# Eight row buffers, later roundings and another order of stores in the table stages of a graph network

**Trace summary.** One profiled execution on the slowest core, in us unless ns is written; L12 is line 12 of the kernel. 1 busy time (PEld: TensorE's weight loads), 2 busy tenths in 40 slices (PEclk: granted clock), 3 DMA queues, 4 the chain that ended last, 5 costly groups with the idle time before them and its releaser, 6 DMA issues.

```text
span 4506.4 us, 73804 instructions
## 1 busy us (share of the span) xinstructions
PE 2822.3 (63%) x21596; PEld 1589.0 (35%) x21596; DVE 2001.1 (44%) x5432; ACT 704.5 (16%) x1826; POOL 3171.0 (70%) x3073
## 2 busy tenths in 40 slices
PE   1123455556554876286688888888575666666665
PEld 1011222233222433275344444444463333333332
DVE  4354677788666777553222222222452222222223
ACT  2100123344443000043000000000022000000002
POOL 3277888888888777614677777777735777777777
PEclk6556788888777999598899999999787888778886
DMA  4222243445455766415788888888646666666665
GB/s 129 82 78 77 62 113 113 140 123 151 142 154 170 247 214 193 142 48 188 247 270 270 265 268 269 269 269 266 213 139 200 191 192 195 195 193 189 195 195 185
DMA packets 507640, 815.82 MB, mean 181 GB/s; under 512 B 60759, under 2 KB 377193, under 8 KB 506378
## 3 DMA queue, kind: packets, MB, share of 16 engines
q1 hardware_dynamic: 362042, 467.29, 31.6%
q0 software_dynamic: 142336, 346.20, 25.6%
q10 hardware_dynamic: 3152, 1.06, 0.1%
HBM read 663.35 MB, written 150.96 MB: 181 GB/s over the span
## 4 chain that ended last, share of the span: by engine, by line
POOL 25%; PE 23%; issue 23%; DMA 13%; DVE 11%; DVEq 3%; ACT 1%; SPq 1%; POOLq 0%; ACTq 0%
POOL ring L749 24%; PE ps L1183 11%; DMA ring<-table,idx_now 8%; DVE area L1518 4%; DMA table<-area 3%; PE ps L1013 3%; DVE big L1381 2%; PE ps L1228 2%; PE ps L1027 2%; DVEq L1384 2%; DMA input<-area 2%; PE ps L1143 1%; PE ps L1150 1%; POOL area L799 1%; DVEq L1381 1%
## 5 line engine op out<-in xcount | busy, mean ns | idle before, releaser
L749 POOL DMA_INDIRECT ring<-table,idx_now x2688 | 2902.0, 1080 | 836.1 <-issue 775.0
L1381 DVE TENSOR_TENSOR big<-big,ps 128x32 f32 (+1 forms) x2688 | 534.1, 199 | 1874.1 <-PE ps L1013 1368.2
L1183 PE MATMUL ps<-area 128*128 128x512 f16 (+2 forms) x5292 | 1310.7, 406 | 3.8 <-ACT big L928 3.8
L1013 PE MATMUL ps<-onehot,ring 128*128 128x32 bf16 x10560 | 367.6, 179 | 1133.6 <-issue 564.0
L1013 PEld LDWEIGHTS ps<-onehot,ring 128*128 128x128 bf16 x10560 | 338.2, 98 | 1287.2 <-issue 1221.7
L1183 PEld LDWEIGHTS ps<-area 128*128 128x128 bf16 x5292 | 529.6, 105 | 612.6 <-issue 218.8
L1518 DVE TENSOR_TENSOR area<-iota_code,area 128x1024 f16<-128x1024 f16 (+4 forms) x544 | 621.4, 1203 | 63.4 <-PE ps L1027 42.4
L1027 PE MATMUL ps<-area 128*128 128x392 f16 x2112 | 506.6, 403 | 179.7 <-DVE area L1518 178.0
L865 ACT ACTIVATE idx_now<-idx_all 128x4 int32 (+3 forms) x620 | 127.6, 207 | 2872.2 <-PE ps L1013 2603.9
L878 ACT ACTIVATE big<-ps 128x392 f16<-128x392 f32 x736 | 348.5, 500 | 359.1 <-PE ps L1027 356.8
L1027 PEld LDWEIGHTS ps<-area 128*128 128x128 f16 x2112 | 228.5, 115 | 418.7 <-DVE area L1518 205.3
(11 more groups left out here) (146 smaller groups left out, 1856.5 us busy)
## 6 DMA issues: line engine op xcount, KB each, us to landing
edge_count<-big SPq DMA_DIRECT2D x23, 3136.0 KB
area<-edge_count SPq DMA_DIRECT2D x98, 736.0 KB
area<-edge_count SPq DMA_DIRECT2D x98, 704.0 KB
ring<-table,idx_now POOLq DMA_INDIRECT x2688
area<-table SPq DMA_DIRECT2D x98, 384.0 KB
big<-edge_count SPq DMA_DIRECT2D x37, 768.0 KB
ring<-input SPq DMA_DIRECT2D x98, 256.0 KB, 2.6
input<-ring SPq DMA_DIRECT2D x48, 512.0 KB, 3.7
```

The source lines that it names most:

```text
L749: pool.indirect_dma_start(out=row_of(layer, g * n + j), out_offset=None, in_=table[layer][:, :], in_offset=bass.IndirectOffsetOnAxis(ap=id ...
L1013: last = nc.tensor.matmul(to[:, m * W:(m + 1) * W], piece_of(layer, k, q, m), onehot[:, k, :], start=(q == 0), stop=(q == PIECES - 1))
L1183: last = nc.tensor.matmul(dense_ps(layer, f, k)[:, 0:(end - h) * HB].rearrange("p (h c) -> p h c", c=HB), unit_rows[b][layer][:, s, piece: ...
L1381: V.tensor_tensor(sums, sums, step, ALU.add).then_inc(s_acc[layer], 1)
```

**Starting point.**

| what | value |
|---|---|
| median of 3 runs | 4505.77 us |
| the profiled execution's own time | 4508.48 us |
| its span | 4506.4 us |
| PE busy | 2822.3 us (63%) |
| DVE busy | 2001.1 us (44%) |
| ACT busy | 704.5 us (16%) |
| POOL busy | 3171.0 us (70%) |
| mean DMA rate | 181 GB/s |
| mean granted TensorE clock | 0.811 |

**Computes.**

```python
def _sage_conv(x, src, dst, Wl, bl, Wr):
    agg = jax.ops.segment_sum(x[src], dst, num_segments=x.shape[0])
    deg = jax.ops.segment_sum(jnp.ones_like(dst, dtype=x.dtype), dst, num_segments=x.shape[0])
    mean = agg / jnp.maximum(deg, 1.0)[:, None]
    return mean @ Wl + bl + x @ Wr
...
h = jnp.maximum(_layernorm(x), 0.0)
h = _sage_conv(h, src, dst, Wl0, bl0, Wr0)      # 128 -> 256
h = jax.nn.relu(_batchnorm(h, g0, b0))
h = _sage_conv(h, src, dst, Wl1, bl1, Wr1)      # 256 -> 256
h = jax.nn.relu(_batchnorm(h, g1, b1))
return x + _sage_conv(h, src, dst, Wl2, bl2, Wr2)   # 256 -> 128
```

**Patch.** All rings of rows and remainders get eight buffers; the remainders and the first stage's ring move to other scratch memory. In the first stage SyncE queues a chunk's transposed rows ahead of its rows, in place of six chunks later; ScalarE, not VectorE, copies the transposed chunk, two chunks behind its own normalisation; GpSimd rounds `mid` two chunks late, not one, and VectorE forms `low` four chunks late, not two, in all stages. The layer norm is split: VectorE forms a group's variances ahead of its use and scales them two chunks before ScalarE needs them.

```diff
-ROW_DEPTH = 4
+ROW_DEPTH = 8
...
-        H0_REST_AT, ROWS_AT, REST_AT, RESTS = 2 * HID, 4 * HID, 16 * HID, 4
+        ROWS_AT, RESTS = 4 * HID, 8
...
+        SCALE_AT = (0, DEPTH, 3 * DEPTH)
...
             def store_h0(n, u, t):
+                store_h0T(n, u)
                 sp.wait_ge(s_low, n + 1)
                 sp.dma_start(tb0[:, ds(n * 2, 2), :],
-                             h0_rows[:, u].rearrange("p j q f -> p j (q f)")).then_inc(s_h0_out[u], 16)
-                if not isinstance(n, int) or n >= T_LAG:
-                    store_h0T(n - T_LAG, (u - T_LAG) % DEPTH)
+                             h0_rows[:, u].rearrange("p j q f -> p j (q f)")).then_inc(s_row_out[u], 16)
...
+            MID_LAG = 2
             def split_h0(n, u, t):
                 pool.wait_ge(s_h0, n * 2 + 2)
-                wait(pool, s_h0_out[u], t * 16)
+                wait(pool, s_row_out[u], t * 16)
                 pool.tensor_copy(h0_rows[:, u, :, 0, :], h0_stage[:, u, :].rearrange("p (j f) -> p j f", j=2)).then_inc(s_hi, 1)
-                if n >= 1:
-                    mid_h0(n - 1, (u - 1) % DEPTH)
+                if n >= MID_LAG:
+                    mid_h0(n - MID_LAG, (u - MID_LAG) % DEPTH)
...
+            T_BACK = 2
             def normalise(n, u, t):
...
+                if not isinstance(n, int) or n >= T_BACK:
+                    keep_h0T(n - T_BACK, (u - T_BACK) % DEPTH, t if u >= T_BACK else t - 1)
+
+            def keep_h0T(n, u, t):
+                act.wait_ge(s_h0T, n + 1)
+                wait(act, s_h0T_out[u], t * 16)
+                nc.scalar.activation(h0T_stage[:, u, :], ps[:, u, 0:CH], ACT.Copy).then_inc(s_h0ev, 1)
...
             def keep_hi(layer, made, n, u, t):
                 act.wait_ge(made, n + 1)
                 v = u % ROW_DEPTH
-                wait(act, s_row_out[v // 2], (t * (DEPTH // ROW_DEPTH) + (u // ROW_DEPTH + (layer - 1) * uses((CHUNKS + 1) // 2, v // 2, ROW_DEPTH // 2))) * 16)
+                act.wait_ge(s_row_out[v // 2], t * 16 + row_stores_before(layer, v // 2) * 16)
...
-            REST_LAG = 2
-
-            def keep_h0T(n, u, t):
+            REST_LAG = 4
+
+            def rest_h0(n, u, t):
+                wait(dve, s_low, n - (RESTS - 1))
+                dve.wait_ge(s_hi, n + 1)
+                V.tensor_tensor(h0_rest[:, u], h0_stage[:, u, :].rearrange("p (j f) -> p j f", j=2), h0_rows[:, u, :, 0, :],
+                                ALU.subtract).then_inc(s_rest, 1)
                 if not isinstance(n, int) or n >= REST_LAG:
                     low_h0(n - REST_LAG, (u - REST_LAG) % DEPTH)
-                dve.wait_ge(s_h0T, n + 1)
-                wait(dve, s_h0T_out[u], t * 16)
-                V.tensor_copy(h0T_stage[:, u, :], ps[:, u, 0:CH]).then_inc(s_h0ev, 1)
-                wait(dve, s_low, n - (REST_LAG - 1))
-                dve.wait_ge(s_hi, n + 1)
-                V.tensor_tensor(h0_rest[:, u % 2], h0_stage[:, u, :].rearrange("p (j f) -> p j f", j=2), h0_rows[:, u, :, 0, :],
-                                ALU.subtract).then_inc(s_rest, 1)
...
-            each_chunk(dve, keep_h0T, before=lambda g: layer_norm(g) if g else None)
+            layer_norm_variance(1)
+            for n in range(CHUNKS):
+                if n == SCALE_AT[1] - 2:
+                    layer_norm_scale(1)
+                    layer_norm_variance(2)
+                if n == SCALE_AT[2] - 2:
+                    layer_norm_scale(2)
+                rest_h0(n, n % DEPTH, n // DEPTH)
```

More of the change, by code:

```diff
@@ L162, in gnn_kernel @@
         RING = RING_HALVES // 2
-        H0_REST_AT, ROWS_AT, REST_AT, RESTS = 2 * HID, 4 * HID, 16 * HID, 4
+        ROWS_AT, RESTS = 4 * HID, 8
         h0_stage = ring_words[:, RING - DEPTH * CH:RING].rearrange("p (u c) -> p u c", c=CH)
         h0_rows = ring[:, 2 * ROWS_AT:2 * ROWS_AT + DEPTH * 2 * PIECES * IN_C].rearrange("p (u j q f) -> p u j q f", u=DEPTH, j=2, q=PIECES)
-        h0_rest = ring_words[:, H0_REST_AT:H0_REST_AT + 2 * CH].rearrange("p (r j f) -> p r j f", r=2, j=2)
-        assert H0_REST_AT + 2 * CH <= ROWS_AT and ROWS_AT + DEPTH * PIECES * IN_C <= RING - DEPTH * CH
+        assert ROWS_AT + DEPTH * PIECES * IN_C <= RING - DEPTH * CH
         h_stage = ring_words[:, 0:2 * DEPTH * HID].rearrange("p (u j c) -> p u j c", u=DEPTH, j=2)
-        row_rest = [None] + [ring_words[:, REST_AT:REST_AT + RESTS * 2 * n].rearrange("p (r j f) -> p r j f", r=RESTS, j=2) for n in (HID, OUT_C)]
-        assert 2 * DEPTH * HID <= REST_AT and REST_AT + RESTS * 2 * HID <= RING
         own1 = ring_words[:, 0:2 * DEPTH * HID].rearrange("p (u k c) -> p u k c", u=DEPTH, k=2)
@@ L176, in gnn_kernel @@
         ln_area = ring_words[:, 0:2 * HID]
-        assert 3 * BLOCKS <= 2 * HID <= H0_REST_AT
+        assert 3 * BLOCKS <= 2 * HID <= ROWS_AT
         mv = ln_area[:, 0:2 * BLOCKS].rearrange("p (b s) -> p b s", s=2)
@@ L230, in gnn_kernel @@
         h0T_stage = area[:, 2 * STEPS:2 * STEPS + DEPTH * CH].rearrange("p (u c) -> p u c", c=CH)
+        h0_rest = area[:, 2 * STEPS + DEPTH * CH:2 * STEPS + (DEPTH + RESTS) * CH].rearrange("p (r j f) -> p r j f", r=RESTS, j=2)
+        assert (DEPTH + RESTS) * CH <= 2 * STEP_COLS
         inverse = area
@@ L234, in gnn_kernel @@
                               for n in (HID, OUT_C)]
+        REST_AT = ROW_DEPTH * PIECES * HID
+        row_rest = [None] + [area[:, REST_AT:REST_AT + RESTS * 2 * n].rearrange("p (r j f) -> p r j f", r=RESTS, j=2) for n in (HID, OUT_C)]
+        assert REST_AT + RESTS * 2 * HID <= PADDED
         unit_words = HB * max(PASS_HBS) + PIECES * HID
@@ L302, in gnn_kernel @@
         s_h0ev = sem("s_h0ev")
-        s_h0_out = [sem(f"s_h0_out{u}") for u in range(DEPTH)]
+        s_row_out = [sem(f"s_row_out{u}") for u in range(DEPTH)]
         s_h0T_out = [sem(f"s_h0T_out{u}") for u in range(DEPTH)]
@@ L354, in gnn_kernel @@
         s_input_out = [sem(f"s_input_out{w}") for w in range(DEPTH // 2)]
-        s_row_out = [sem(f"s_row_out{w}") for w in range(ROW_DEPTH // 2)]
         s_h2 = sem("s_h2")
@@ L379, in dense_kept, with row_stores_before @@
             return sum(copies[:layer]) + copies[layer] * passes // PASSES
+        def row_stores_before(layer, w):
+            return uses(CHUNKS, w, DEPTH) + (layer - 1) * uses((CHUNKS + 1) // 2, w, ROW_DEPTH // 2)
         def gathered_before(layer):
@@ L536, in _ @@
             tb0 = table[0].rearrange("(b p) f -> p b f", p=P)
-            T_LAG = DEPTH - 2
             def store_h0T(n, u):
@@ L543, in store_h0 @@
             def store_h0(n, u, t):
+                store_h0T(n, u)
                 sp.wait_ge(s_low, n + 1)
                 sp.dma_start(tb0[:, ds(n * 2, 2), :],
-                             h0_rows[:, u].rearrange("p j q f -> p j (q f)")).then_inc(s_h0_out[u], 16)
-                if not isinstance(n, int) or n >= T_LAG:
-                    store_h0T(n - T_LAG, (u - T_LAG) % DEPTH)
+                             h0_rows[:, u].rearrange("p j q f -> p j (q f)")).then_inc(s_row_out[u], 16)
             each_chunk(sp, store_h0)
             for u in range(DEPTH):
-                sp.wait_ge(s_h0_out[u], 16 * uses(CHUNKS, u, DEPTH))
+                sp.wait_ge(s_row_out[u], 16 * uses(CHUNKS, u, DEPTH))
             sp.sem_inc(s_tables, 1)
-            for n in range(CHUNKS - T_LAG, CHUNKS):
-                store_h0T(n, n % DEPTH)
             for u in range(DEPTH):
@@ L644, in stores @@
                 for w in range(ROW_DEPTH // 2):
-                    sp.wait_ge(s_row_out[w], layer * 16 * uses(pairs, w, ROW_DEPTH // 2))
+                    sp.wait_ge(s_row_out[w], 16 * row_stores_before(layer + 1, w))
                 sp.sem_inc(s_tables, 1)
@@ L725, in _ @@
             pool.memset(tile_row[:, COUNT_STEPS:STEP_COLS], 0.0).then_inc(s_const, 1)
+            MID_LAG = 2
             def split_h0(n, u, t):
                 pool.wait_ge(s_h0, n * 2 + 2)
-                wait(pool, s_h0_out[u], t * 16)
+                wait(pool, s_row_out[u], t * 16)
                 pool.tensor_copy(h0_rows[:, u, :, 0, :], h0_stage[:, u, :].rearrange("p (j f) -> p j f", j=2)).then_inc(s_hi, 1)
-                if n >= 1:
-                    mid_h0(n - 1, (u - 1) % DEPTH)
+                if n >= MID_LAG:
+                    mid_h0(n - MID_LAG, (u - MID_LAG) % DEPTH)
             def mid_h0(n, u):
                 pool.wait_ge(s_rest, n + 1)
-                pool.tensor_copy(h0_rows[:, u, :, 1, :], h0_rest[:, u % 2]).then_inc(s_mid, 1)
+                pool.tensor_copy(h0_rows[:, u, :, 1, :], h0_rest[:, u]).then_inc(s_mid, 1)
             for n in range(CHUNKS):
                 split_h0(n, n % DEPTH, n // DEPTH)
-            mid_h0(CHUNKS - 1, 0)
+            for n in range(CHUNKS - MID_LAG, CHUNKS):
+                mid_h0(n, n % DEPTH)
             def gather(layer):
@@ L855, in normalise @@
                                          bias=biases[:, j:j + 1], scale=scales[:, j:j + 1]).then_inc(s_h0, 1)
-            each_chunk(act, normalise, before=group_sd)
```

(28 more changed lines are left out.)

**Forecast.** It took a store loop to bound the first stage and waits for four row buffers the later ones, with ScalarE, then TensorE, bounding after the change: 4505.8 - 114 - 30 - 18 = 4344 us, range 4318 to 4388.

**After the run.** New time over old: 0.9617, so faster.

The changed kernel took 4334.82 us, the median of 4 runs (4329.95 to 4340.35), against 4508.32 us for the kernel before in the same comparison: ratio 0.9617, 95% interval 0.9600 to 0.9633. That is 173.5 us less; the forecast was 4344 us with a range of 4318 to 4388.

A forecast was written before the change was run, and what follows sets the result against it.

The forecast's parts named there:

- forecast 114 us: First table stage: breaking the loop through the transposed store takes the stage from 180 to 66 us, 114 us gained.
- ScalarE would bound: First stage after the change: ScalarE needs 0.78 us plus 0.4 us for the copy, 1.2 us a chunk, 59 us.
- the variances' 8 us: First stage: second group's variances come ahead of the first remainder, some 8 us, partly hidden by ScalarE's eight buffers.
- The part given to ScalarE's copy: First stage: ScalarE makes the transposed copy, an estimated 0.4 us a chunk, as part of breaking the loop.
- forecast 30 and 18 us: Second and third stages: eight row buffers end ScalarE's 5.33 us wait and TensorE should bound, gaining 30 and 18 us.
- the floor: Later stages: undisturbed TensorE does 16 matmuls in 5.40 and 3.77 us, so 392 take 132 and 92 us.
- the longer lags and fuller DMA queues: Later stages: these take some of the 35 and 23 us on offer, leaving 30 and 18.

**Why the prediction was right, and where its terms were off.**

The direction, the size and the main cause were right. 105.3 of the 174.9 us gained in the profiled runs come from the first table stage, where before the change one loop set the pace. The store of the transposed rows of chunk n-8 was queued behind the row store of chunk n-2, the row store waited for the `low` piece that VectorE makes at step n, and VectorE then waited for that store to land before its copy. Six chunks of queueing and two of lag used up all eight buffers, so each chunk paid the whole loop, 3.71 us, of which VectorE idled 2.63. Queueing that store five chunks back in the old kernel, one constant, took 76.7 us off: two chunks then shared each loop, with VectorE's copies starting at 103.46, 105.24 and 107.17 us. Four back took 103.0 us off, some 1.24 us a chunk; VectorE's own work, 1.2 us a chunk, was then almost as long. The Trainium skill, page "DMA: Bandwidth & Descriptors", section "Anatomy of one DMA — SWDGE (gpsimd) path", says that "DMA engines do not wait on semaphores": the wait happens on the sequencer that issues, before the DMA is dispatched. The section is about DMAs that GpSimd issues; the trace agrees for SyncE's stores. In the timeline of the old kernel the transposed store (L541), whose data VectorE had copied eight turns earlier, is queued 0.63 us behind the row store (L545) that had waited for its `low` piece (L1336), and VectorE's next copy started at 149.03 us, after 2.63 us of waiting for it to land:

```profile
145.98 0.42 DVE L1336 TENSOR_TENSOR ring<-ring 128x256 bf16<-128x256 f32 x1
...
146.57 0.37 SPq L545 DMA_DIRECT2D table<-ring  x1
...
147.20 0.34 SPq L541 DMA_DIRECT2D input<-area  x1
```

**First stage, forecast 114 us, measured 105.3.** In the prediction it was said that ScalarE would bound at 1.2 us a chunk, 59 us for 49, and that the variances' 8 us would be partly hidden. ScalarE's turn was 1.03 us, since its copy (0.37) and normalisation (0.87) overlap at their ends; SyncE's two stores, 1.16 us a chunk, were the slower, and with the transposed rows of two chunks in one store the stage ended 4.4 us sooner. The rest was mis-sized: no row was stored until VectorE had made the second group's variances (its first `low` started at 55.6 us, before at 47.1), and it stopped again for the third group's. Spreading them between the chunks gained 6.7 us of the stage. The end was mis-sized by 3.6 us too: before, the gathers began 4.2 us after the last `low` had started (227.3 to 231.5), now 7.8 us (118.4 to 126.2). SyncE was behind by then and queued the last row store at 122.88 us, with transposed stores in between that the old kernel queued only after its last row store. That the forecast pace, 1.2 us a chunk, is close to the 1.17 measured is luck: the engine named as the limit was not the one. The part given to ScalarE's copy was wrong too: with the copy put back on VectorE the kernel took 4336.8 us, as long as the changed one.

**Later stages, forecast 30 and 18 us, measured 42.8 and 20.8.** The mechanism named, four row buffers as the limit, was right: with eight and nothing else changed the kernel before gained 127.9 us. But the floor, the least time that TensorE needs for its matmuls, was mis-read, and so the size. I took 16 matmuls in 5.40 us for TensorE's undisturbed pace. Windows view of that stretch and, from the changed kernel, of 16 such matmuls in 3.72 us (the third number from the end is the granted clock, as a share of full speed):

```profile
2019.60:2025.00 5.40, 5.38 (x16) 4.13 (x16) 0.60 (x1) 0.17 (x1) 1.90 (x2) 0.68 0.67 243
```
```profile
1953.20:1957.00 3.80, 3.72 (x16) 2.96 (x16) 2.49 (x4) 1.97 (x4) 2.90 (x3) 1.00 0.55 203
```

The 5.40 us were taken at a mean granted clock of 0.68, so partly at 1.2 and partly at 2.4 GHz, after an idle wait of 3.12 us; at 2.4 GHz throughout it is 3.72 us. By that the second stage's floor is 392 / 16 x 3.72 = 91 us, not 132, and 76 us were on offer there, not 35. The slow groups are seen in the old kernel's timeline, TensorE alone:

```profile
2034.25 3.72 PE L1213 MATMUL ps<-w,ring 128*128 128x256 f32 x16 [1.55 <-DVE ring L1698]
2041.50 6.75 PE L1213 MATMUL ps<-w,ring 128*128 128x256 f32 x16 [3.53 <-DVE ring L1698]
2048.43 3.72 PE L1213 MATMUL ps<-w,ring 128*128 128x256 f32 x16 [0.18 <-DVE ring L1698]
```

The Trainium skill, page "TensorE: Matmul & The Clock Gate", section "HAM oscillation — how this bites in real kernels", describes it: waits between short bursts of matmuls let the clock gate fall back to the lower clock, and the burst after pays. The trace agrees in part: 6.75 us behind a wait of 3.53 against 3.72 behind 0.18, and every such group of this stage behind a wait under 1.6 us took 3.71 or 3.72 us. But the length of the wait alone doesn't tell: of the groups behind waits of 3.16 to 3.32 us, seven (2083 to 2125 us) took 3.72 us and four took 5.40 to 6.61.

The third stage's floor was mis-read by more. The 16 matmuls in 3.77 us, behind a wait of only 0.89, ran at a granted clock of 0.50 throughout (windows view, 3374.04 to 3377.81 us). In the changed kernel the same 16 took 2.05 us, at 1.00:

```profile
3202.82 2.05 PE L1261 MATMUL ps<-w,ring 128*128 128x128 f32 x16 [1.67 <-ACT ring L934]
```

By that TensorE's floor there is 392 / 16 x 2.05 = 50 us, not 92. It isn't what bounds that stage: with the lag of two the stage took 73.5 us and TensorE still idled 20.5, waiting for the ReLU on ScalarE (8.1 of it before its first matmul). What bounds it then no run shows.

**What the prediction had no term for: a loss of 62 us inside the change.** The prediction said that the longer lags and fuller DMA queues would take "some" of 35 and 23 us, and left 10 for it. The longer lag took 62.1 us: with the later stages' lag put back to two, and nothing else, those stages fell from 135.7 and 100.0 to 100.1 and 73.5 us, and the kernel from 4334.8 to 4268.6. The same kind of loop as in the first stage had been tightened in another place. SyncE queues, in order, a pair's input store and then its row store, which waits for `low`. With a lag of four chunks, the ReLU of pair p lets out the row store of pair p-3 and behind it the input store of p-2; that store must land before the ReLU of p+2. From 1951.48, when an input store was queued, to 1955.88, the ReLU that it released, and on to the input store queued at 1961.27, is 9.8 us, for two pairs: 4.9 us a pair, over TensorE's 3.72. With a lag of two a loop of this length would hold three pairs, an estimated 3.3 us each, and TensorE bounds the second stage. Queueing the input store ahead of the blocked row store, the lag left at four, gave 58.3 of the 62.1 us, which shows that the block at the queue's head was the cost.

So the nearness of the total, 9 us from the forecast, is luck in good part. With the lag of two kept, the later stages fell from 178.5 and 120.8 to 100.1 and 73.5 us: 78.4 and 47.3 us, or 77.7 more than the 30 and 18 forecast, by the floors read too high. The loop that was missing took 62.1 of them back. Stage by stage the forecast was off by -8.7, +12.8 and +2.8 us; 6.0 us more came in the first gathers' stretch, by no cause that I can show, within the 20 us by which that stretch varies between kernels.

**What to carry to other kernels.**

Count how many chunks share a loop: the number of buffers less every lag on the way round (chunks by which a store is queued late, plus chunks by which a piece is computed late), plus the one that is on its way even when no buffer is spare. In the old first stage that is 8 - 6 - 2 + 1, one chunk for the 3.71 us; with the store queued five chunks back it is two. The time of a chunk is the loop's length over that number, down to what the slowest engine needs, and a lag made longer on one engine can eat the slack of another ring through an in-order store queue; don't queue a ready store behind one that still waits. Before a busy stretch is taken as TensorE's floor, look at the clock it was granted there.

**What the runs showed of the hardware.**

The DMA queue of SyncE held the first stage through the number of its stores: the same bytes in three stores for two chunks, not four, went from 269 to 286 GB/s in the same 20 us, from one execution of each. And the same group of 16 matmuls took 3.72 or 6.75 us within 15 us of one trace, behind idle waits of 1.55 and 3.53 us, though waits of 3.16 to 3.32 us were followed by 3.72 us in seven of eleven groups. The matmuls of the second stage became 10.0 us cheaper in the changed kernel (108.2 to 98.2 us busy) and 20.2 us cheaper with the lag of two (88.0), without a change to them.
